# Keys innermost in the state of layer 0, and the queries of layer 1 woven between its v units

## The chip, the cores and the metric

The kernel runs on one core of a Trainium2 chip. Its time is the device time of one execution in microseconds (us), the median of several runs. The core's engines run side by side and meet at semaphores: TensorE (PE; its weight loads are shown apart as PEld), VectorE (DVE), ScalarE (ACT), GpSimd (POOL) and SyncE (SP), which issues the DMA transfers.

## The reference, cut to what matters

Two transformer layers work on x of shape (8, 1024, 128). The change touches the attention of each, and both are linear attentions.

Layer 0, 16 heads of 8 key and 8 value dimensions:

```python
Q, K = relu(rope(h @ wq)), relu(rope(h @ wk))
kv_cumsum = cumsum(einsum('blhd,blhm->blhdm', K, v), axis=1)
k_cumsum  = cumsum(K, axis=1)
out = einsum('blhd,blhdm->blhm', Q, kv_cumsum) / (einsum('blhd,blhd->blh', Q, k_cumsum)[..., None] + EPS)
```

Layer 1, 64 heads of 64, where for each token the heads are the sequence:

```python
q, k, v = relu(x @ Wq) * SCALE, relu(x @ Wk), x @ Wv
kv  = einsum('bsid,bsjd->bsdj', k, v)
out = einsum('bsid,bsdj->bsij', q, kv) / (einsum('bsid,bsd->bsi', q, k.sum(axis=2))[..., None] + EPS)
out = out.reshape(b, s, 64 * 64) @ Wo + bo
```

As kv is indexed by a feature of k and a head j of v and k is summed, the kernel multiplies v by the key sums ks and then needs, per token, one 64x64 product of q and the scaled v.

## The kernel before

The 8192 rows are 64 tiles of 128 tokens, worked on in 32 pairs. The functions run one after the other: modulation, `layer0`, `layer1_attention`, `layer1_ffn`. Each engine has its own instruction list, written out in order by hand; `X.mark` and `X.wait` are semaphore increments and waits.

**`layer0`.** For each pair n and tile t in it: POOL makes the products of keys and values `kv` (16 heads x 8 keys x 9, the ninth "value" a 1 that gives the denominator) in `multiply` (L417); PE sums them over the tokens with a triangular matrix (L572) and adds the state of the tile before (L574) in three PSUM banks of 6, 5 and 5 heads; ACT copies the banks to `cum` (L497). Queries times `cum` gives `prod`: tile 0 on DVE in `product` (L687), tile 1 on POOL in `attend` (L425). DVE then sums `prod` over the 8 keys in `reduce` (L691). The layout is heads, keys, values, values innermost, so the operand of the reduction is `"p h d m -> p h m d"`, with a step of 9 floats along the summed axis.

The order of DVE in a round is: norm of pair n+2, rotation of n+1, `product` of n, gate of n-1 from `y_ps` (L721), `reduce(n, 0)`, `add_x` (L661), statistics and `scale` of the second norm (L642), `reduce(n, 1)`, denominators, `o` (L743), third norm, `y` (L654). POOL's order is: `rotate` (L407), `multiply` tile 0, `attend`, `multiply` tile 1, `bias` (L430), `w_lo` (L448).

**`layer1_attention`.** A round g of the loop over pairs is a list of places from `places(g)`. Each place is a unit of PE work in one of three slots of the PSUM ring (two banks each): "k", "v" and "q" units project 512 columns of the weights (8 heads) with 12 matmuls (L1114 to L1116), "att" places multiply v and q of six or seven tokens (L1145), "ks" and "turn" fold the key sums and transpose h. PE may begin a unit when the unit three places before has been evacuated (`acquire`). Before the change a round reads:

```
att0 att1 ks0 k0 k1 att2 att3 k2 k3 att4 att5 k4 k5 att6 att7 k6 att8 att9
v0 v1 v2 v3 v4 v5 v6 v7   q0 q1 q2 q3 q4 q5 q6 q7   k7 turn2
```

A v unit is evacuated by DVE (four instructions, L1254); a q unit half by ACT (two of L1036, the even heads) and half by DVE (two of L1262, the odd heads), into `qa`; a k unit by DVE (L1237, L1240; after k7 also L1244 and L1245). `qa` holds also the attention output of the pair before, which the output projection reads: four blocks of 16 heads (`output`, L1159, 64 recorded matmuls each), set behind the units in `WO_AFTER` on PE, here v2, v3, v5 and v6. After the fourth, ACT copies the output to `gated` (L1053), PE transposes it (`turn_back`, L1168) after q0, and DVE adds the residual (`residual`, L1282 and L1285) after q2.

Of the kernel before, what the change touches and what calls it, by code (L numbers as in the profile page):

```python
# [293 lines left out]
def layer0(nc, inputs, mods, next_w, w_hi, w_lo, out):  # L294
# [15 lines left out]
    with s.stack:  # L310
# [10 lines left out]
        rotated = sb("l0_rotated", [P, 2, 2 * D])  # L321
        qk = sb("l0_qk", [P, 2, 2, 2 * D])
        v1 = sb("l0_v1", [P, 2, 2, H0, V0])
        kv = sb("l0_kv", [P, 2, 2, H0, D0, V0])
        cum = sb("l0_cum", [P, 2, H0, D0, V0])
        prod = sb("l0_prod", [P, 2, H0, D0, V0])
        nd = sb("l0_numden", [P, 2, H0, V0])
        den, rden = sb("l0_den", [P, 2, H0]), sb("l0_rden", [P, 2, H0])
        o, oT = sb("l0_o", [P, 2, D]), sb("l0_oT", [P, 2, P])
# [28 lines left out]

        def products(t, par):

            flat = "p h d m -> p (h d) m"
            return (prod[:, t].rearrange(flat), cum[:, t].rearrange(flat), qk[:, par, t, 0:D].unsqueeze(2).to_broadcast([P, D, V0]))

        with nc.Block() as block:

# [26 lines left out]
            @block.gpsimd  # L392
            def _(pool):
                pool.memset(eps[:, :], EPS_LN)
                pool.memset(v1[:, :, :, :, :], 1.0)
                pool.memset(cum[:, 1], 0.0).then_inc(ready, 1)
                qk_done.give_ahead(pool)
                cum_ps_done.give_ahead(pool)
                rotated_done.give_ahead(pool)
                sums_done.give_ahead(pool)  # L400
                y_done.give_ahead(pool)
                pool.wait_ge(loaded, LOADS * 16)

                def rotate(n, par):
                    raw_done.wait(pool, n + 1)
                    rotated_done.wait(pool, n)
                    straight_done.mark(pool.tensor_tensor(  # L407
                        straight[:, :, :].rearrange("p t (g d) -> p t g d", d=D0),
                        raw[:, par].rearrange("p t (g d) -> p t g d", d=D0),
                        cos_sb[:, bass.ds(n * 2, 2), :].unsqueeze(2).to_broadcast([P, 2, 2 * H0, D0]), ALU.mult))  # L410

                def multiply(n, par, tiles=range(2)):
                    qk_done.wait(pool, n + 1)
                    cum_ps_done.wait(pool, 6 * (n - 1))
                    for t in tiles:
                        k = qk[:, par, t, D:2 * D].rearrange("p (h d) -> p h d", d=D0)
                        kv_done.mark(pool.tensor_tensor(  # L417
                            kv[:, par, t], k.unsqueeze(3).to_broadcast([P, H0, D0, V0]),
                            v1[:, par, t].unsqueeze(2).to_broadcast([P, H0, D0, V0]), ALU.mult))

                def attend(n, par):
                    cum_done.wait(pool, 6 * n + 6)
                    sums_done.wait(pool, 2 * n)
                    dst, sums, q = products(1, par)
                    prod_done[1].mark(pool.tensor_tensor(dst, sums, q, ALU.mult))  # L425

                def bias(n):
                    x1_done.wait(pool, n + 1)
                    y_done.wait(pool, n)
                    biased_done.mark(pool.tensor_tensor(  # L430
                        biased[:, :, :], x1[:, :, :], consts[:, M0_BIAS2, :].unsqueeze(1).to_broadcast([P, 2, D]), ALU.add))

                rotate(0, 0)
                multiply(0, 0)

                def body(i, b):
                    n = i * RING + b
                    if in_range(i, b + 1, RING):
                        rotate(n + 1, (b + 1) % 2)
# [12 lines left out]

            @block.scalar
            def _(act):
# [37 lines left out]
                def sums(n, t):  # L492
                    prod_done[t].wait(act, n)
                    for k in range(BANKS):
                        heads, width = bank(k)
                        cum_ps_done.wait(act, 6 * n + 3 * t + k + 1)
                        cum_done.mark(act.copy(cum[:, t, heads].rearrange("p h d m -> p (h d m)"), cum_ps[:, k, 0:width]))  # L497

                def attended(n):
                    oT_ps_done.wait(act, n + 1)  # L500
# [40 lines left out]
            def _(pe):  # L541
# [24 lines left out]
                def sums(n, t, par):  # L566
                    kv_done.wait(pe, 2 * n + t + 1)
                    for k in range(BANKS):
                        heads, width = bank(k)

                        cum_done.wait(pe, 6 * n + 3 * t + k - 3 + 1)
                        pe.matmul(cum_ps[:, k, 0:width], upto_sb[:, :],  # L572
                                  kv[:, par, t, heads].rearrange("p h d m -> p (h d m)"), start=True, stop=False)
                        cum_ps_done.mark(pe.matmul(  # L574
                            cum_ps[:, k, 0:width], last_sb[:, :],
                            cum[:, 1 - t, heads].rearrange("p h d m -> p (h d m)"), start=False, stop=True))

                def attended(n):
                    o_done.wait(pe, n + 1)
# [33 lines left out]
            def _(dve):  # L613
# [74 lines left out]

                def reduce(n, t):
                    prod_done[t].wait(dve, n + 1)  # L690
                    sums_done.mark(dve.tensor_reduce(nd[:, t], prod[:, t].rearrange("p h d m -> p h m d"), AX.X, ALU.add))  # L691

                A, B1, B2, C = 3, 1, 2, 8

# [85 lines left out]
def layer1_attention(nc, x, w_hi, w_lo, wo, mods, ident, fold, out):  # L780
# [17 lines left out]
    NB = len(BATCHES)  # L798
    W = DH + 1
    LAST = PAIRS - 1  # L800
    WO_AFTER = (2, 3, 5, 6)
    WO_BLOCK = HEADS // len(WO_AFTER)


    def places(g):
# [15 lines left out]
                seq += [("k", u) for u in range(keys, upto)]  # L821
                keys = upto
        if loop or g < LAST:
            seq += [("v", u) for u in range(UNITS)]
            seq += [("q", u) for u in range(UNITS)]
            if loop or g + 2 <= LAST:
                seq.append(("k", UNITS - 1))
            if loop or g + 3 <= LAST:
# [3 lines left out]
    ROUND = len(places(0))  # L832
    assert ROUND == len(places(-1)) and ROUND % 3 == 0
    EVERY = ("att", "ks", "turn", "k0", "v", "q", "k")
    BY = {"act": ("att", "ks", "q"), "dve": ("att", "turn", "k0", "v", "k", "q"), "pe": EVERY}

    def count(by, g, n):

# [11 lines left out]
    with s.stack:  # L850
# [87 lines left out]
        with nc.Block() as block:  # L938
# [80 lines left out]
            def _(act):  # L1019
# [12 lines left out]
                def queries(g, n, u):  # L1032
                    unit_ready(act, g, n)
                    for par, ab, ps in pieces(g, n):
                        if par == 0:
                            last = act.activation(qa[half(ab), :, heads_of(u, par), :].rearrange("p t c s -> p c t s"), ps,  # L1036
                                                  ACT.Relu, scale=SCALE)
                    evac["act"].mark(last)

                def key_sums(g, n):  # L1040
# [19 lines left out]
                def body(g, odd):  # L1060
                    for n, (w, u) in plan(g):
# [6 lines left out]
                            if isinstance(g, int) and g < 0:  # L1068
                                key_column(g)
                        elif w == "q":  # L1070
                            if u == 0 and (not isinstance(g, int) or g >= 0):
                                copy_output(g)
                            queries(g, n, u)
                        elif w == "turn":
# [10 lines left out]
            def _(pe):  # L1085
# [46 lines left out]
                def attend(g, n, k):  # L1132
                    t0, m = batch(k)
                    if k == 0:

                        wait_evacuated(pe, "act", g - 1, at(g - 1, "q", UNITS - 1))
                        wait_evacuated(pe, "dve", g - 1, at(g - 1, "q", UNITS - 1))
                        ks_col_done.wait(pe, g + 1)
                    acquire(g, n)
                    settle(pe, pe_settled)  # L1140
# [30 lines left out]
                def body(g, odd):  # L1171
                    for n, (w, u) in plan(g):
# [6 lines left out]
                        else:  # L1179
                            project(g, n, w, u, odd)  # L1180
                        if not isinstance(g, int) or g >= 0:
                            if w == "v" and u in WO_AFTER:
                                output(g, WO_AFTER.index(u))
                            if isinstance(g, int) and g == LAST and (w, u) == ("att", NB - 1):
                                for k in range(len(WO_AFTER)):
                                    output(g, k)
                                turn_back(g)
                            if (w, u) == ("q", 0):
                                turn_back(g)

                body(-1, 1)
# [3 lines left out]
            def _(dve):  # L1195
# [58 lines left out]
                        last = dve.tensor_tensor(v[half(ab), :, heads_of(u, par), :].rearrange("p t c s -> p c t s"), ps, scale, ALU.mult)  # L1254
                    evac["dve"].mark(last)

                def queries(g, n, u):

                    unit_ready(dve, g, n)
                    for par, ab, ps in pieces(g, n):  # L1260
                        if par == 1:
                            last = dve.tensor_scalar(qa[half(ab), :, heads_of(u, par), :].rearrange("p t c s -> p c t s"), ps,  # L1262
                                                     0.0, SCALE, ALU.max, ALU.mult)
                    evac["dve"].mark(last)

                def attend(g, n, k):

                    t0, m = batch(k)
# [23 lines left out]
                def body(g, odd):  # L1292
                    link.start(steps_of(-1) + (sum(steps_of(r) for r in range(g)) if isinstance(g, int) else g * steps_of(g))
                               if not isinstance(g, int) or g >= 0 else 0)
                    after = None if isinstance(g, int) and g < 0 else ("q", 2) if has(g, 1) else places(g)[-1]
                    for n, (w, u) in plan(g):
                        if w == "att":
                            attend(g, n, u)
                        elif w == "v":
                            values(g, n, u)  # L1300
                        elif w == "q":
                            queries(g, n, u)
                        elif w in ("k", "k0"):
                            keys(g, n, u, pair_of(w, u, g, odd))
                        elif w == "turn":
# [5 lines left out]
                            residual(g)  # L1311
                        if has(g, 3) and (w, u) == ("v", 3):
                            measure(g + 3)
                        if has(g, 3) and (w, u) == ("v", 6):
                            normalise(g + 3)
                    assert link.n == steps_of(g), (link.n, steps_of(g))

# [816 lines left out]
```

How the kernel before makes its waits and increments, by code:

```python
    def wait(self, engine, count):  # L97
        if not isinstance(count, int) or count + self.ahead > 0:
            engine.wait_ge(self.sem, count + self.ahead)
# [44 lines left out]
    def wait(self, count):  # L145
        self.engine.wait_ge(self.sem, count)
# [12 lines left out]
    def then(self, instruction):  # L159
        self.n += 1
        instruction.then_inc(self.sem, 1)
        self.engine.wait_ge(self.sem, self.base + self.n)
# [30 lines left out]
            @block.sync  # L193
            def _(sp):
                for layer, (c, w) in enumerate(((L0_c, L0_wmod), (L1_c, L1_wmod))):
                    sp.dma_start(cT[:, layer, :], c).then_inc(loaded, 16)
                    sp.dma_start(wmod[:, layer, :], w).then_inc(loaded, 16)
                for n, row in enumerate((L0_ln_g, L0_ln_b, L1_bo, L1_ln2_g, L1_ln2_b)):
                    sp.dma_start(rows[:, n, :], row.rearrange("(a d) -> a d", a=1).to_broadcast([P, D])).then_inc(loaded, 16)
                next_inputs.start(sp)
                sp.wait_ge(tiles_done, 1)
                sp.dma_start(mods.rearrange("m p d -> p m d"), tile[:, 0:M_COUNT, :]).then_inc(stored, 16)
                sp.wait_ge(stored, 16)
# [1 line left out]
            @block.scalar  # L205
            def _(act):
                act.wait_ge(loaded, 9 * 16)
                act.activation(cneg[:, :, :], cT[:, :, :], ACT.Exp, scale=-1.0).then_inc(exp_done, 1)
# [1 line left out]
            @block.tensor  # L210
            def _(pe):
                pe.wait_ge(silu_done, 1)
                for layer in range(2):
                    for half, width in ((0, 512), (1, 256)):
```

## Time and profile before

| | |
|---|---|
| median of 3 runs | 3347.2 us (3344.03 to 3348.34) |
| the profiled execution | 3344.94 us, span 3343.1 us |
| busy share of the span | PE 85%, PEld 73%, DVE 84%, ACT 32%, POOL 26% |
| `layer0` | first product on DVE at 55.2 us, last at 629.2 us |
| `layer1_attention` | first projection of PE at 686 us, last att matmuls at 2751 us |

A row of the timeline is a start, a length, an engine and line, the operation with what it writes and reads, and a count; in brackets stands the idle time before it and what ended it. Equal neighbours are merged into one row. A matmul's length includes the way through the array: distances between starts tell how fast they follow each other.

### The profile page before, as it was taken

The page shows a single profiled execution, that of the slowest core. Times are in us where ns is not written, and L with a number is a line of the kernel's source. Part 1 is how long each engine was busy: PE and PEld are TensorE (multiplying, and loading weights), DVE is VectorE, ACT ScalarE, POOL GpSimd, SP SyncE. Part 2 cuts the span into 40 slices and gives each one's busy share as a digit, 9 for nine tenths or more (in the row PEclk, how much of TensorE's full clock was granted, in tenths as well). Part 3 has the DMA queues.
Part 4 walks back from the last instruction along what each step waited for, and adds up shares of the span by engine and source line. Part 5 has one row for each costly group of instructions (what it writes and reads, how often), then busy time and mean ns, then how long its engine had stood idle before and what let it go on. Part 6 is the DMA issues. An engine that isn't in the chain of part 4 may idle for free. (4 is left out here: it accounts for less than half of the span.)

```text
span 3343.1 us, 92216 instructions
## 1 busy us (share of the span) xinstructions
PE 2846.0 (85%) x37618; PEld 2449.5 (73%) x37618; DVE 2808.3 (84%) x5724; ACT 1057.5 (32%) x2488; POOL 875.3 (26%) x920
## 2 busy tenths in 40 slices
PE   4767677369999999999999999999999985888876
PEld 2333333269998998999899899899989985788622
DVE  5999999778888888888888888888888873777599
ACT  2333333212233223223222322322322232555344
POOL 3555556302111111211111111121111121222166
PEclk8888878789999999999999999999999998989899
DMA  2000000210000000000000000000000002111133
GB/s 56 24 26 24 26 23 23 52 31 7 7 8 10 7 7 12 7 7 10 9 7 7 12 7 7 11 8 7 10 9 7 5 9 83 39 38 39 40 98 85
DMA packets 104354, 75.41 MB, mean 23 GB/s; under 512 B 8384, under 2 KB 101312, under 8 KB 103872
## 3 DMA queue, kind: packets, MB, share of 16 engines
q1 hardware_dynamic: 104000, 70.19, 7.4%
q8 instruction: 282, 4.62, 0.6%
q14 instruction: 72, 0.59, 0.1%
HBM read 48.21 MB, written 21.95 MB: 21 GB/s over the span
## 5 line engine op out<-in xcount | busy, mean ns | idle before, releaser
L1114 PE MATMUL l_ring<-l_hT_hi,l_w_hi 128*128 128x256 f32 x3072 | 905.4, 295 | 37.6 <-DVE l_qa L1262 21.6
L1115 PE MATMUL l_ring<-l_hT_lo,l_w_hi 128*128 128x256 f32 x3072 | 859.9, 280 | 0.0
L1116 PE MATMUL l_ring<-l_hT_hi,l_w_lo 128*128 128x256 f32 x3072 | 859.7, 280 | 0.0
L1254 DVE TENSOR_TENSOR l_v<-l_ring,l_ks 64x512 f32<-64x512 f32 x1024 | 706.1, 690 | 138.7 <-PE l_ring L1116 124.1
L1005 POOL TENSOR_TENSOR l_qa<-l_qa,l_rden 128x384 f32<-128x384 f32 (+1 forms) x320 | 279.2, 883 | 1373.4 <-ACT l_qa L1030 1308.8
L1114 PEld LDWEIGHTS l_ring<-l_hT_hi,l_w_hi 128*128 128x128 f32 x3072 | 578.5, 188 | 80.8 <-ACT l_qa L1036 27.0
L1115 PEld LDWEIGHTS l_ring<-l_hT_lo,l_w_hi 128*128 128x128 f32 x3072 | 580.0, 189 | 0.1
L1116 PEld LDWEIGHTS l_ring<-l_hT_hi,l_w_lo 128*128 128x128 f32 x3072 | 579.3, 189 | 0.0
L1159 PE MATMUL l_o_ps<-l_qa,l_wo 64*128 64x128 f32 x8192 | 492.9, 272 | 1.9 <-DVE l_qa L1277 1.9
L1159 PEld LDWEIGHTS l_o_ps<-l_qa,l_wo 64*128 64x128 f32 x8192 | 469.1, 186 | 18.6 <-issue 2.1
L1036 ACT ACTIVATE l_qa<-l_ring 64x512 f32<-64x512 f32 x512 | 321.0, 627 | 196.4 <-PE l_ring L1116 193.3
L1262 DVE TENSOR_SCALAR l_qa<-l_ring 64x512 f32<-64x512 f32 x512 | 355.8, 695 | 11.3
L1145 PE MATMUL l_ring<-l_v,l_qa 64*64 64x65 f32 x16384 | 302.4, 224 | 47.8 <-DVE l_qa L1262 35.8
L1145 PEld LDWEIGHTS l_ring<-l_v,l_qa 64*64 64x64 f32 x16384 | 276.5, 136 | 75.8 <-issue 59.6
L1240 DVE SCALAR_TENSOR_TENSOR l_ksum<-l_ring,l_ksum 128x1024 f32<-128x1024 f32 x224 | 274.3, 1224 | 36.7 <-PE l_ring L1116 32.6
L1053 ACT COPY l_gated<-l_o_ps 128x256 f32<-128x256 f32 x32 | 11.9, 373 | 788.6 <-PE l_o_ps L1159 788.6
L1029 ACT ACTIVATE l_rden<-l_ring,l_eps_att 128x6 f32<-128x6 f32 (+1 forms) x320 | 85.4, 267 | 458.9 <-PE l_ring L1145 449.8
L417 POOL TENSOR_TENSOR l_kv<-l_qk,l_v 128x1152 f32<-128x1152 f32 x64 | 178.1, 2783 | 104.4 <-ACT l_qk L490 88.3
L572 PE MATMUL l_cum_ps<-l_kv,l_upto 128*128 128x360 f32 (+1 forms) x384 | 196.3, 599 | 8.5 <-POOL l_kv L417 4.5
L1277 DVE TENSOR_TENSOR l_qa<-l_ring,l_rden 128x384 f32<-128x384 f32 (+1 forms) x320 | 187.2, 585 | 11.3
L574 PE MATMUL l_cum_ps<-l_cum,l_last 128*128 128x360 f32 (+1 forms) x384 | 181.6, 559 | 0.0
L1030 ACT COPY l_qa<-l_ring 128x384 f32<-128x384 f32 (+1 forms) x320 | 168.5, 526 | 0.0
(214 smaller groups left out, 3653.6 us busy)
## 6 DMA issues: line engine op xcount, KB each, us to landing
l_staged<-L_wqkv SPq DMA_DIRECT2D x32, 192.0 KB, 2.4
l_x<-x SPq DMA_DIRECT2D x64, 64.0 KB
x<-l_y SPq DMA_DIRECT2D x64, 64.0 KB
l_h<-x SPq DMA_DIRECT2D x64, 64.0 KB
l_xres<-x SPq DMA_DIRECT2D x64, 64.0 KB
l_wo<-L_wo SPq DMA_DIRECT2D x2, 2048.0 KB, 17.5
x<-l_xres SPq DMA_DIRECT2D x64, 64.0 KB
fa_x<-x SPq DMA_DIRECT2D x64, 64.0 KB
```

Source lines behind the costliest of these rows:

```text
L572: pe.matmul(cum_ps[:, k, 0:width], upto_sb[:, :], kv[:, par, t, heads].rearrange("p h d m -> p (h d m)"), start=True, stop=False)
L1005: last = pool.tensor_tensor(part, part, rden[:, k, 1, 0:m].unsqueeze(2).to_broadcast([P, m, HEADS]), ALU.mult)
L1036: last = act.activation(qa[half(ab), :, heads_of(u, par), :].rearrange("p t c s -> p c t s"), ps, ACT.Relu, scale=SCALE)
L1114: pe.matmul(ps[:, c], w_hi[:, cols], hi, start=True, stop=False)
L1115: pe.matmul(ps[:, c], w_hi[:, cols], lo, start=False, stop=False)
L1116: last = pe.matmul(ps[:, c], w_lo[:, cols], hi, start=False, stop=True)
L1145: last = pe.matmul(ps[half(sub), ab, t], qa[half(ab), t0 + t, :, sub], v[half(ab), t0 + t, :, sub], start=True, stop=True)
L1159: last = pe.matmul(o_ps[:, sub, 0:P], wo_sb[half(sub), j, :], qa[half(sub), :, j, :], start=j == 0, stop=j == HEADS - 1)
L1240: last = dve.scalar_tensor_tensor(acc, ps, 0.0, acc, ALU.max, ALU.add)
L1254: last = dve.tensor_tensor(v[half(ab), :, heads_of(u, par), :].rearrange("p t c s -> p c t s"), ps, scale, ALU.mult)
L1262: last = dve.tensor_scalar(qa[half(ab), :, heads_of(u, par), :].rearrange("p t c s -> p c t s"), ps, 0.0, SCALE, ALU.max, ALU.mult)
L1277: evac["dve"].mark(dve.tensor_tensor(qa[:, t0:t0 + m, :, 0], ps[:, :, 0:DH], rden[:, k, 0, 0:m].unsqueeze(2).to_broadcast([P, m, HEADS]), ...
```

## The change

In `layer0` the buffers `kv`, `cum` and `prod` are laid out heads, values, keys, with the 8 keys innermost. Every product and copy has as many elements as before; in `multiply` now the value operand is the one that is repeated along the innermost axis and the key operand repeats along the middle one, in `products` the query operand repeats along the middle axis, and the reduction reads neighbours.

In `layer1_attention`:

- The list of v and q units of a round becomes v0 v1 v2 v3 q0 q1 v4 q2 q3 v5 q4 q5 v6 q6 v7 q7.
- The output blocks stand behind v2, q0, q2 and q4, each ahead of the q units that overwrite the heads it reads.
- All four evacuations of a q unit are ACT's (L1036); DVE's `queries` (L1262) is gone, and with it DVE's part in freeing those slots.
- ACT's copy of the output (L1053) stands ahead of q5's evacuation, PE's transposes of it behind v6, DVE's residual behind v7, and the normalisation for pair g+3 behind v5 instead of v6.
- The round before the loop keeps its order (q0 k0 q1 k1 ...), with ACT evacuating the q units alone.

```diff
-        kv = sb("l0_kv", [P, 2, 2, H0, D0, V0])
-        cum = sb("l0_cum", [P, 2, H0, D0, V0])
-        prod = sb("l0_prod", [P, 2, H0, D0, V0])
+        kv = sb("l0_kv", [P, 2, 2, H0, V0, D0])
+        cum = sb("l0_cum", [P, 2, H0, V0, D0])
+        prod = sb("l0_prod", [P, 2, H0, V0, D0])
...
-            flat = "p h d m -> p (h d) m"
-            return (prod[:, t].rearrange(flat), cum[:, t].rearrange(flat), qk[:, par, t, 0:D].unsqueeze(2).to_broadcast([P, D, V0]))
+            q = qk[:, par, t, 0:D].rearrange("p (h d) -> p h d", d=D0)
+            return prod[:, t], cum[:, t], q.unsqueeze(2).to_broadcast([P, H0, V0, D0])
...
-                            kv[:, par, t], k.unsqueeze(3).to_broadcast([P, H0, D0, V0]),
-                            v1[:, par, t].unsqueeze(2).to_broadcast([P, H0, D0, V0]), ALU.mult))
+                            kv[:, par, t], k.unsqueeze(2).to_broadcast([P, H0, V0, D0]),
+                            v1[:, par, t].unsqueeze(3).to_broadcast([P, H0, V0, D0]), ALU.mult))
...
-                    sums_done.mark(dve.tensor_reduce(nd[:, t], prod[:, t].rearrange("p h d m -> p h m d"), AX.X, ALU.add))
+                    sums_done.mark(dve.tensor_reduce(nd[:, t], prod[:, t], AX.X, ALU.add))
...
-    WO_AFTER = (2, 3, 5, 6)
+    WO_AFTER = (("v", 2), ("q", 0), ("q", 2), ("q", 4))
...
-            seq += [("v", u) for u in range(UNITS)]
-            seq += [("q", u) for u in range(UNITS)]
+            seq += [("v", 0), ("v", 1), ("v", 2), ("v", 3), ("q", 0), ("q", 1), ("v", 4), ("q", 2), ("q", 3), ("v", 5), ("q", 4),
+                    ("q", 5), ("v", 6), ("q", 6), ("v", 7), ("q", 7)]
...
-    BY = {"act": ("att", "ks", "q"), "dve": ("att", "turn", "k0", "v", "k", "q"), "pe": EVERY}
+    BY = {"act": ("att", "ks", "q"), "dve": ("att", "turn", "k0", "v", "k"), "pe": EVERY}
...
                     for par, ab, ps in pieces(g, n):
-                        if par == 0:
-                            last = act.activation(qa[half(ab), :, heads_of(u, par), :].rearrange("p t c s -> p c t s"), ps,
-                                                  ACT.Relu, scale=SCALE)
+                        last = act.activation(qa[half(ab), :, heads_of(u, par), :].rearrange("p t c s -> p c t s"), ps,
+                                              ACT.Relu, scale=SCALE)
...
-                            if u == 0 and (not isinstance(g, int) or g >= 0):
+                            if u == 5 and (not isinstance(g, int) or g >= 0):
                                 copy_output(g)
...
-                            if (w, u) == ("q", 0):
+                            if (w, u) == ("v", 6):
                                 turn_back(g)
...
-                    after = None if isinstance(g, int) and g < 0 else ("q", 2) if has(g, 1) else places(g)[-1]
+                    after = None if isinstance(g, int) and g < 0 else ("v", 7) if has(g, 1) else places(g)[-1]
...
-                        if has(g, 3) and (w, u) == ("v", 6):
+                        if has(g, 3) and (w, u) == ("v", 5):
                             normalise(g + 3)
```

## Rows read from the trace of the kernel before

**Rows 1.** Busy time by engine in stretches (start:end, then busy us, clock, DMA).

```profile
200.00:400.00 200.00, 136.20 (x382) 74.11 (x380) 193.33 (x386) 64.35 (x177) 114.86 (x64) 0.84 0.09 25
...
1007.00:1071.00 64.00, 61.48 (x1062) 58.58 (x1062) 56.31 (x99) 18.65 (x41) 10.32 (x13) 1.00 0.03 9
```

**Rows 2.** Timeline of DVE in `layer0`, one round from product to product.

```profile
331.37 1.35 DVE L687 TENSOR_TENSOR l_prod<-l_cum,l_qk 128x1152 f32<-128x1152 f32 x1
333.24 0.42 DVE L721 TENSOR_TENSOR l_x<-l_y_ps,l_mods 128x256 f32<-128x256 f32 x1 [0.52 <-PE l_y_ps L589]
...
335.69 1.53 DVE L661 TENSOR_TENSOR l_x<-l_x 128x256 f32<-128x256 f32 x1
...
338.19 2.01 DVE L642 SCALAR_TENSOR_TENSOR l_scaled<-l_x,l_mean_var,l_mods 128x128 f32<-128x128 f32 x2
340.12 2.18 DVE L691 TENSOR_REDUCE l_numden<-l_prod 128x144 f32<-128x1152 f32 x1
...
350.32 1.35 DVE L687 TENSOR_TENSOR l_prod<-l_cum,l_qk 128x1152 f32<-128x1152 f32 x1
```

**Rows 3.** Timeline of POOL in the same round.

```profile
331.56 3.24 POOL L417 TENSOR_TENSOR l_kv<-l_qk,l_v 128x1152 f32<-128x1152 f32 x1 [3.38 <-PE l_cum_ps L574]
334.77 2.18 POOL L425 TENSOR_TENSOR l_prod<-l_cum,l_qk 128x1152 f32<-128x1152 f32 x1
336.90 2.40 POOL L417 TENSOR_TENSOR l_kv<-l_qk,l_v 128x1152 f32<-128x1152 f32 x1
339.28 0.77 POOL L430 TENSOR_TENSOR l_biased<-l_x,l_mods 128x256 f32<-128x256 f32 x1
```

**Rows 4.** Instructions by line: duration ns min/median/max, first and last start.

```profile
L661 DVE TENSOR_TENSOR l_x<-l_x x32: 414/1830/2247, 70.6 to 645.9; 128x256 f32<-128x256 f32 x32
...
L407 POOL TENSOR_TENSOR l_straight<-l_raw,l_cos x32: 1258/1312/1715, 41.2 to 610.9; 128x512 f32<-128x512 f32 x32
```

**Rows 5.** Groups by line: two reductions of 512 floats in the second layer's FFN.

```profile
L1845 DVE TENSOR_REDUCE fb_of_batch<-fb_chosen 128x8 f32<-128x512 f32 x1 | 1.1, 1078 | 0.0
...
L1836 DVE TENSOR_REDUCE fb_gate<-fb_gates 128x64 f32<-128x512 f32 x1 | 0.7, 686 | 0.0
```

**Rows 6.** Timeline of PE in one round of `layer1_attention`.

```profile
1011.06 0.36 PE L1114 MATMUL l_ring<-l_hT_hi,l_w_hi 128*128 128x256 f32 x1 [0.29 <-DVE l_qa L1277]
...
1028.51 0.38 PE L1114 MATMUL l_ring<-l_hT_hi,l_w_hi 128*128 128x256 f32 x1
1032.94 3.85 PE L1159 MATMUL l_o_ps<-l_qa,l_wo 64*128 64x128 f32 x64
...
1042.11 0.39 PE L1114 MATMUL l_ring<-l_hT_hi,l_w_hi 128*128 128x256 f32 x1
1045.13 3.85 PE L1159 MATMUL l_o_ps<-l_qa,l_wo 64*128 64x128 f32 x64
...
1054.28 0.39 PE L1114 MATMUL l_ring<-l_hT_hi,l_w_hi 128*128 128x256 f32 x1
1057.22 0.38 PE L1168 MATMUL l_o_ps<-l_ident,l_gated 128*128 128x128 f32 x2
1057.35 0.37 PE L1114 MATMUL l_ring<-l_hT_hi,l_w_hi 128*128 128x256 f32 x1
...
1075.26 0.36 PE L1114 MATMUL l_ring<-l_hT_hi,l_w_hi 128*128 128x256 f32 x1 [0.29 <-DVE l_qa L1277]
```

**Rows 7.** Timeline of DVE at the end of that round.

```profile
1056.00 2.80 DVE L1254 TENSOR_TENSOR l_v<-l_ring,l_ks 64x512 f32<-64x512 f32 x4 [1.03 <-PE l_ring L1116]
1058.83 4.28 DVE L1262 TENSOR_SCALAR l_qa<-l_ring 64x512 f32<-64x512 f32 x6
1063.13 0.42 DVE L1282 TENSOR_TENSOR l_gated<-l_o_ps,l_mods 128x256 f32<-128x256 f32 x1
...
1064.05 7.14 DVE L1262 TENSOR_SCALAR l_qa<-l_ring 64x512 f32<-64x512 f32 x10
```

**Rows 8.** Instructions by line: ACT's share of the query evacuation.

```profile
L1036 ACT ACTIVATE l_qa<-l_ring x512: 591/626/725, 724.6 to 2736.2; 64x512 f32<-64x512 f32 x171
```

More of the change, by code:

```diff
@@ L496, in sums @@
                         cum_ps_done.wait(act, 6 * n + 3 * t + k + 1)
-                        cum_done.mark(act.copy(cum[:, t, heads].rearrange("p h d m -> p (h d m)"), cum_ps[:, k, 0:width]))
+                        cum_done.mark(act.copy(cum[:, t, heads].rearrange("p h m d -> p (h m d)"), cum_ps[:, k, 0:width]))
                 def attended(n):
@@ L572, in sums @@
                         pe.matmul(cum_ps[:, k, 0:width], upto_sb[:, :],
-                                  kv[:, par, t, heads].rearrange("p h d m -> p (h d m)"), start=True, stop=False)
+                                  kv[:, par, t, heads].rearrange("p h m d -> p (h m d)"), start=True, stop=False)
                         cum_ps_done.mark(pe.matmul(
                             cum_ps[:, k, 0:width], last_sb[:, :],
-                            cum[:, 1 - t, heads].rearrange("p h d m -> p (h d m)"), start=False, stop=True))
+                            cum[:, 1 - t, heads].rearrange("p h m d -> p (h m d)"), start=False, stop=True))
                 def attended(n):
@@ L1136, in attend @@
                         wait_evacuated(pe, "act", g - 1, at(g - 1, "q", UNITS - 1))
-                        wait_evacuated(pe, "dve", g - 1, at(g - 1, "q", UNITS - 1))
+                        wait_evacuated(pe, "dve", g - 1, at(g - 1, "v", UNITS - 1))
                         ks_col_done.wait(pe, g + 1)
@@ L1181, in body @@
                         if not isinstance(g, int) or g >= 0:
-                            if w == "v" and u in WO_AFTER:
-                                output(g, WO_AFTER.index(u))
+                            if (w, u) in WO_AFTER:
+                                output(g, WO_AFTER.index((w, u)))
                             if isinstance(g, int) and g == LAST and (w, u) == ("att", NB - 1):
@@ L1255, in values @@
                     evac["dve"].mark(last)
[L1257 to L1264, printed above, removed]
                 def attend(g, n, k):
@@ L1300, in body @@
                             values(g, n, u)
-                        elif w == "q":
-                            queries(g, n, u)
                         elif w in ("k", "k0"):
```

## The prediction, made before the change was run

> **What bounds the kernel now.** I looked first at the busy time of the engines by stretch. DVE works 193.3 of 200 us in `layer0`, so that stage goes at DVE's pace; in `layer1_attention` PE works 61.5 of 64.0 us, with DVE at 56.3 close behind [rows 1]. PE's granted clock is 1.00 there, its upper level of 2.4 GHz, so no clock is left to win in that stage. The two halves of the change lie one in each stage, and I read each from one round of the timeline.
>
> `layer0`: a round lasts 350.32 - 331.37 = 18.95 us on DVE, with one wait of 0.52 for PE in it [rows 2]. But DVE's busy time hides a second bound. The addition of x (L661) takes 1.53 us here and 0.41 at its shortest [rows 2, 4]. It ends at 337.22, 0.27 after POOL's product ended at 336.95; of the pair L642 the last ends at 340.20, 0.15 after POOL's bias at 340.05 [rows 2, 3]. Instructions of DVE with two operands in SBUF stand still while POOL works. POOL's own 3.24 us product began at 331.56, inside DVE's product (331.37 to 332.72), and took 0.84 more than its sibling's 2.40 [rows 2, 3]. So from the product P = 331.37 to the end of L642 at P + 8.83 DVE mostly follows POOL: product 1.35, then POOL 2.1 (what is left of kv), 2.1, 2.4 and 0.8 to 340.05, P + 8.68. Only from there on does DVE set the pace.
>
> `layer1_attention`: a round, first k unit to first k unit, lasts 1075.26 - 1011.06 = 64.20 us [rows 6]. PE has no wait up to v7 at 1054.28, 43.22 us after k0. DVE takes v7 up at 1056.00, 1.72 later, and from there runs to the evacuation that releases the next k0 without a gap: 1075.26 - 1056.00 = 19.26 us, in which PE waits [rows 6, 7]. A round is 43.22 + 1.72 + 19.26: PE's part, then DVE's part.
>
> **The change part by part: `layer0`.** The reduction reads 1152 floats with a step of 9 in 2.18 us [rows 2]. The same instruction over 512 floats costs 1078 ns with a step of 8 (its input is `"p t e -> p e t"`) and 686 with neighbours [rows 5]: 0.77 ns per float for the step. For 1152 that is 0.88; DVE's product of 1152 neighbours takes 1.35, which would make it 0.83. I take 0.85, two times in a round, 64 in all.
>
> The second reduction (340.12) lies in the part that DVE sets: its 0.85 counts in full. The first (between 333.24 and 335.69) does not. In this round it would end at 334.84, and the addition behind it meets POOL's second product, begun at 334.77; its end stays 337.22 and nothing is won. In rounds without the wait for PE the reduction ends at about P + 1.35 + 0.34 + 1.2 = P + 2.9, before POOL's first product ends at P + 3.43. The addition then slips in between two POOL instructions, as it does at 336.95 today, and the two instructions of L642 end behind POOL's second and third product instead of the third and the bias. That ends them near P + 8.4 instead of 8.83: 0.43. I take this for half of the rounds: 0.85 + 0.2 = 1.05 a round, 32 rounds, -34 us.
>
> If the two engines merely shared bandwidth, both reductions would count, 2 x 0.85 x 32 = 54 us; -54 is the far bound. The Trainium skill (SBUF — State Buffer, Who interferes with whom) says that the pair of ports which DVE and GpSimd share is an exclusive lock and that a DVE instruction with two SBUF inputs contends with a GpSimd one that reads SBUF; by that rule, and the trace agrees with the ends 0.27 and 0.15 us behind POOL's, the sum for this stage is -27 to -41.
>
> POOL's three products a round have the same 1152 elements and no step above one, only other repeats. No row shows these forms at this size. The nearest row on one side is the present price, 2.18 and 2.40; on the other is L407, whose second operand repeats in the middle over runs of 8: 512 elements in 1.31 [rows 4]: the line from L430 (256 in 0.77) to L425 (1152 in 2.18) [rows 3] gives 1.17 for 512, so such a form costs 12% more. I take no change; 12% is 0.28 each, and as the three stand in the chain of POOL above, 0.28 x 3 x 32 = +27. PE's and ACT's operands stay whole runs of 360 or 432 floats: nothing, also because PE works 136 and ACT 64 of 200 us [rows 1].
>
> **`layer1_attention`.** PE's part grows: seven q units (q0 to q6) and the transposes now stand ahead of v7. Three units take 1032.94 - 1028.51 = 4.43 with the hand-over at their ends, two take 1045.13 - 1042.11 = 3.02: 1.41 a unit; the transposes take 1057.35 - 1057.22 = 0.13 [rows 6]. 7 x 1.41 + 0.13 = 10.00. The four output blocks are all ahead of v7 as before. DVE's part shrinks by its sixteen query instructions, 4.28 + 7.14 = 11.42 [rows 7]; the residual (0.92, 1063.13 to 1064.05) stays in it, now right behind v7, as does k7. Net -1.42 a round; the 31 rounds that have q units give -44 us.
>
> This needs three covers. First, ACT evacuates four of 0.626 [rows 8], 2.5 us a unit, where DVE and ACT had 1.43 side by side. The tightest place is v7, which takes q5's slot: PE asks 3 x 1.41 + 0.13 = 4.36 after q5's start, ACT is done 1.41 + 0.3 + 2.5 = 4.21 after it. The cover is 0.15; without it PE waits, on the path. q2 after q0 and q3 after q1 have an output block (3.8) between them and room. Second, v units four slots apart: v6 is done by DVE 1.72 + 2.80 = 4.52 after its start, and q7, which takes its slot, asks at 4.36: a wait of 0.16 that falls behind v7, where PE has time. Third, ACT's output copy stands ahead of q5's evacuation and waits for the fourth block, but q5 itself comes on PE behind that block: 0.37 us against 1.41, free; q5 is all that queues behind it, and the transposes come a unit later. The next att0 waits for ACT's q7, done 1.72 + 2.5 = 4.2 after q7's start, PE gets there after 3.2: a wait of 1 us (1.1 today), but DVE's chain over k7, its sums and the turned h is later and sets ks and k0. The measure and normalise steps on DVE find it idle between v units. No DMA is added or moved past another; SP's store waits for `y_done`, which comes later by some us in a round of 63 and is waited for by nobody until the next round. In the round before the loop PE's pair of units (2 x 1.41) is already as long as DVE's (1.43 + 1.25): 0, at best a few us.
>
> Bounds: all of PE's idle time is 64.0 - 61.5 = 2.5 a round, -78 us. On the other side, q units at 1.51 each with a hand-over, 0.7, and a wait at v7 of 0.3 leave -0.4, -13 us.
>
> **Sum.** Profiled execution 3344.9 (span 3343.1 and 1.8 around it), 2.3 under the median of the runs, 3347.2, and inside their scatter. 3344.9 - 34 - 44 = 3267.
>
> **Rivals.** (a) The reduction does not get faster, since something else makes it 2.18, or POOL's products get 12% dearer, which eats most of it: `layer0` gives 0 to -7, the time is 3294 to 3301. Against it stand the two reductions of 512. (b) The weave gives little: hand-overs and ring waits appear between the mixed units; with -13 there, 3298. For it: the cover of 0.15 at v7. (c) Both reductions count and PE's idle time nearly vanishes: -54 - 78, 3213. For it: PE would be the only bound left; against: the tail over v7, residual, k7 is still DVE's. (d) The other side: POOL pays for the values repeated innermost. One mechanism: each of its three products in a round becomes x us longer and DVE's two-operand instructions wait behind them, 96x in all. It decides from 96x > 78, x = 0.81 us, a third of a product of 2.40. At x = 1 the time is 3267 + 96 = 3363. Against it: all steps of its operands are 0 or 1, as now. The change does what it says in all of them; that it is hidden everywhere has no support, as each half shortens a chain I followed.
>
> **Chances.** Forecast 0.62, own range 3248 to 3287; (a) 0.12; (b) 0.14; (c) 0.06; (d) 0.03, and 0.03 for a mixture of (a) and (b) that ends within 0.2%. 0.2% is 6.7 us, about what a measurement of this kernel can tell from no change. Faster 0.94, same 0.03, slower 0.03. The range goes to 3230 below, half way to (c), and to 3305 above, past (a) and (b).
>
> **What would show it.** L691 at 1.3 to 1.4 us (step one); L417 and L425 at their lengths; rounds of `layer0` of 17.5 to 18.1 us between products, with L661 in some of them beginning before POOL's L425. In `layer1_attention` rounds of 62.6 to 63.0 us, no L1262, L1036 x4 at 2.5 us, PE without a wait from k0 to v7 and DVE without a gap from v7 to the release of k0. The prediction is wrong if PE waits for ACT's L1036 before v7, if L417 is longer than 2.7, or if the round ends on another chain.

## The result and the profile after

| | before | after |
|---|---|---|
| median | 3345.61 us (4 runs, 3343.30 to 3348.34) | 3271.24 us (4 runs, 3270.99 to 3273.57) |
| profiled execution, span | 3344.94, 3343.1 | 3270.99, 3269.2 |
| busy: PE, DVE, ACT, POOL | 85%, 84%, 32%, 26% | 87%, 74%, 42%, 27% |

The ratio is 0.9779, 95% interval 0.9762 to 0.9796. The forecast was 3267 with a range of 3230 to 3305.

First the busy time by stretch, which answers to [rows 1]; the second stretch is one round and a little of `layer1_attention`.

```profile
200.00:400.00 200.00, 141.60 (x396) 76.77 (x396) 193.85 (x418) 68.03 (x188) 122.58 (x67) 0.86 0.09 27
976.00:1039.00 63.00, 61.13 (x1063) 58.34 (x1062) 45.49 (x85) 28.66 (x58) 10.50 (x14) 1.00 0.03 8
```

DVE is as busy in `layer0` as before, at 418 instructions in 200 us instead of 386: part of its "work" is standing still. In layer 1 it fell from 56 to 45 us a round, while PE stayed at 61.

The round of `layer0` on DVE, against [rows 2]:

```profile
299.18 1.35 DVE L687 TENSOR_TENSOR l_prod<-l_cum,l_qk 128x1152 f32<-128x1152 f32 x1
300.45 0.42 DVE L721 TENSOR_TENSOR l_x<-l_y_ps,l_mods 128x256 f32<-128x256 f32 x1
300.78 1.34 DVE L691 TENSOR_REDUCE l_numden<-l_prod 128x144 f32<-128x1152 f32 x1
302.04 0.80 DVE L661 TENSOR_TENSOR l_x<-l_x 128x256 f32<-128x256 f32 x1
...
303.79 3.86 DVE L642 SCALAR_TENSOR_TENSOR l_scaled<-l_x,l_mean_var,l_mods 128x128 f32<-128x128 f32 x2
307.58 1.34 DVE L691 TENSOR_REDUCE l_numden<-l_prod 128x144 f32<-128x1152 f32 x1
...
316.94 1.35 DVE L687 TENSOR_TENSOR l_prod<-l_cum,l_qk 128x1152 f32<-128x1152 f32 x1
```

and POOL beside it, against [rows 3]:

```profile
299.37 3.19 POOL L417 TENSOR_TENSOR l_kv<-l_qk,l_v 128x1152 f32<-128x1152 f32 x1 [3.38 <-ACT l_qk L490]
302.52 2.81 POOL L425 TENSOR_TENSOR l_prod<-l_cum,l_qk 128x1152 f32<-128x1152 f32 x1
305.28 2.23 POOL L417 TENSOR_TENSOR l_kv<-l_qk,l_v 128x1152 f32<-128x1152 f32 x1
307.47 0.76 POOL L430 TENSOR_TENSOR l_biased<-l_x,l_mods 128x256 f32<-128x256 f32 x1
```

The reductions take 1.34 instead of 2.18, a round 316.94 - 299.18 = 17.76 instead of 18.95. The addition L661 ends at 302.84, 0.28 behind the end of POOL's first product: it has got in ahead of the second, which is on record from 302.52 and lasts 2.81, where it lasts 2.62 when nothing gets in. The two L642 then last 3.86 us, until 307.65, 0.14 behind the end of POOL's third product. Every fourth round is different, and lasts 18.45:

```profile
334.71 1.35 DVE L687 TENSOR_TENSOR l_prod<-l_cum,l_qk 128x1152 f32<-128x1152 f32 x1
336.89 0.42 DVE L721 TENSOR_TENSOR l_x<-l_y_ps,l_mods 128x256 f32<-128x256 f32 x1 [0.83 <-PE l_y_ps L589]
...
338.49 2.46 DVE L661 TENSOR_TENSOR l_x<-l_x 128x256 f32<-128x256 f32 x1
```

DVE waits 0.83 for PE, so the addition is ready at 338.49, after POOL has begun its second product at 338.06, and stands still until that one ends. From first to last product the layer takes 598.40 - 55.40 = 543.0 us, where it was 573.9.

Minimum, median and maximum of the instructions, against [rows 4] and [rows 8]. First the two POOL products before the change:

```profile
L417 POOL TENSOR_TENSOR l_kv<-l_qk,l_v x64: 2215/2406/3412, 45.0 to 619.2; 128x1152 f32<-128x1152 f32 x64
L425 POOL TENSOR_TENSOR l_prod<-l_cum,l_qk x32: 2167/2178/2522, 56.1 to 634.6; 128x1152 f32<-128x1152 f32 x32
```

then after it:

```profile
L691 DVE TENSOR_REDUCE l_numden<-l_prod x64: 1339/1342/1354, 56.8 to 608.4; 128x144 f32<-128x1152 f32 x64
L417 POOL TENSOR_TENSOR l_kv<-l_qk,l_v x64: 2168/2352/3353, 45.0 to 590.1; 128x1152 f32<-128x1152 f32 x64
L425 POOL TENSOR_TENSOR l_prod<-l_cum,l_qk x32: 2610/2804/2916, 56.3 to 604.1; 128x1152 f32<-128x1152 f32 x32
L661 DVE TENSOR_TENSOR l_x<-l_x x32: 427/803/2612, 69.3 to 614.7; 128x256 f32<-128x256 f32 x32
L1035 ACT ACTIVATE l_qa<-l_ring x1024: 597/624/652, 692.6 to 2662.4; 64x512 f32<-64x512 f32 x171
```

POOL's product of queries and state, L425, got longer, 2.61 instead of 2.17 at its shortest. The products of keys and values did not; at their shortest they lost 0.05.

The round of layer 1, PE first [rows 6], then DVE's end of it [rows 7]. The lines have numbers one to ten lower than before.

```profile
976.32 0.36 PE L1113 MATMUL l_ring<-l_hT_hi,l_w_hi 128*128 128x256 f32 x1 [0.29 <-DVE l_qa L1267]
...
1028.21 0.38 PE L1167 MATMUL l_o_ps<-l_ident,l_gated 128*128 128x128 f32 x2
1028.34 0.37 PE L1113 MATMUL l_ring<-l_hT_hi,l_w_hi 128*128 128x256 f32 x1
...
1035.76 1.98 PE L1144 MATMUL l_ring<-l_v,l_qa 64*64 64x65 f32 x112 [0.95 <-ACT l_qa L1035]
1038.16 0.67 PE L1122 MATMUL l_ring<-l_ksum,l_fold 128*128 128x256 f32 x2 [0.42 <-DVE l_hT_lo L1227]
1039.12 0.36 PE L1113 MATMUL l_ring<-l_hT_hi,l_w_hi 128*128 128x256 f32 x1 [0.29 <-DVE l_qa L1267]
```

```profile
1028.41 2.80 DVE L1253 TENSOR_TENSOR l_v<-l_ring,l_ks 64x512 f32<-64x512 f32 x4 [3.85 <-PE l_ring L1115]
1031.45 2.80 DVE L1253 TENSOR_TENSOR l_v<-l_ring,l_ks 64x512 f32<-64x512 f32 x4 [0.25 <-PE l_ring L1115]
1034.28 0.42 DVE L1272 TENSOR_TENSOR l_gated<-l_o_ps,l_mods 128x256 f32<-128x256 f32 x1
...
1035.09 1.22 DVE L1239 SCALAR_TENSOR_TENSOR l_ksum<-l_ring,l_ksum 128x1024 f32<-128x1024 f32 x1
```

1039.12 - 976.32 = 62.80 us, where it was 64.20. DVE takes v7 up at 1031.45, 55.13 after k0 (forecast 43.22 + 10.00 + 1.72 = 54.94), and k0 comes 7.67 later (forecast 19.26 - 11.42 = 7.84).

### The profile page after: what moved, and what is told of

It is laid out like the page before. It is cut to its first block and busy times, and to the rows that moved or that the text cites. A ratio compares the mean times of both kernels' runs of the same rounds, so it can differ in the third digit from the quotient of the medians.

```text
span 3269.2 us, 91992 instructions
## 1 busy us (share of the span) xinstructions
PE 2828.9 (87%) x37618; PEld 2435.9 (75%) x37618; DVE 2418.3 (74%) x5212; ACT 1374.5 (42%) x3000; POOL 887.4 (27%) x920
## 5 line engine op out<-in xcount | busy, mean ns | idle before, releaser
L1035 ACT ACTIVATE l_qa<-l_ring 64x512 f32<-64x512 f32 x1024 | 637.7, 623 | 621.4 <-PE l_ring L1115 612.4
L1144 PE MATMUL l_ring<-l_v,l_qa 64*64 64x65 f32 x16384 | 295.7, 224 | 40.0 <-ACT l_qa L1035 31.8
L417 POOL TENSOR_TENSOR l_kv<-l_qk,l_v 128x1152 f32<-128x1152 f32 x64 | 172.0, 2688 | 103.9 <-ACT l_qk L490 101.5
L463 ACT ACTIVATE l_std<-l_mean_var,l_eps 128x2 f32<-128x2 f32 x96 | 28.4, 296 | 320.9 <-DVE l_mean_var L636 320.9
L1962 PE MATMUL fc_e_ps<-f_w,fc_y1T 128*128 128x512 f32 x256 | 122.6, 628 | 37.8 <-DVE fc_acc L1988 36.9
```

Source lines behind the costliest of these rows:

```text
L1144: last = pe.matmul(ps[half(sub), ab, t], qa[half(ab), t0 + t, :, sub], v[half(ab), t0 + t, :, sub], start=True, stop=True)
```

## The experiments

Ten kernels were run, each beside the kernel before, whose medians were 3345.0 to 3347.4. Times are medians, a round is the distance from product to product in `layer0` and from one copy of the key sums by ACT (L1058 before, L1057 after, the "ks copy") to the next in layer 1.

| kernel | median us | ratio to before (95%) | layer0 round | layer 1 round |
|---|---|---|---|---|
| before | 3347.30 | | 18.94 | 64.20 |
| after | 3271.24 | 0.9779 (0.9762 to 0.9796) | 17.77, each fourth 18.45 | 62.80 |
| l0_only | 3317.27 | 0.9918 (0.9905 to 0.9932) | 17.76, each fourth 18.44 | 64.28 |
| l1_only | 3304.49 | 0.9874 (0.9859 to 0.9889) | 18.94 | 62.77 |
| weave_split | 3373.80 | 1.0082 (1.0067 to 1.0098) | 17.76 | 65.80, some 66.7 |
| no_weave | 3529.34 | 1.0541 (1.0522 to 1.0560) | 17.77 | 71.7 |
| first_stepped | 3289.02 | 0.9832 (0.9819 to 0.9846) | all 18.45 | 62.81 |
| second_stepped | 3300.75 | 0.9863 (0.9848 to 0.9878) | 18.61, each fourth 19.28 | 62.80 |
| attend_repeat | 3257.52 | 0.9733 (0.9719 to 0.9746) | 17.32, some 18.0 | 62.79 |
| residual_early | 3258.42 | 0.9739 (0.9726 to 0.9753) | 17.77 | 62.30 |
| scale_between | 3234.90 | 0.9661 (0.9647 to 0.9674) | 16.78, each fourth 17.96 | 62.35 |
| rotate_ahead | 3242.48 | 0.9685 (0.9672 to 0.9698) | 17.4, some 16.8 | 62.30 |

The ratios stand as recorded with their intervals; a quotient of two medians can differ from them by up to 0.0008. A half interval of 0.0014 is about 4.5 us, and part of that scatter lies where no edit reaches. From the last ks copy to the end, mostly the second layer's FFN, the five traces with the new layer 1 as it stands in the full change last 648.3 (the full change), 648.8, 651.2, 655.7 and 655.8 us, at a granted clock of 0.91 in the first and 0.89 in the last two, `second_stepped` and `first_stepped`:

```profile
2620.80:3269.20 648.40, 513.22 (x3693) 398.14 (x3693) 445.53 (x1412) 286.11 (x685) 212.27 (x316) 0.91 0.18 55
2631.90:3287.70 655.80, 525.98 (x3693) 409.30 (x3693) 446.27 (x1412) 286.74 (x685) 212.68 (x316) 0.89 0.18 54
```

For edits in layer 0 the distance from its first to its last product is therefore the better measure: before 573.9, after and `l0_only` 543.0, `first_stepped` 558.1, `second_stepped` 570.1, `attend_repeat` 528.7, `residual_early` 543.0, `scale_between` 517.4, `rotate_ahead` 525.7.

**Each layer alone.** `l0_only` has the new `layer0` and the old `layer1_attention`, `l1_only` the reverse.

> Only the layout of layer 0 is changed; layer 1 is as before. If the parts add up as the trace says (the stretch between first and last product is 30.9 us shorter), the time is 3345.6 - 31 = 3315, with rounds of 17.8 us and a few of 18.45. If instead the layout were worth the full 2 x 0.85 x 32 = 54, it would be 3291; if it were worth nothing and layer 1 had given all, 3345.

> Only the order and the engines of layer 1's queries are changed. By rounds of 62.8 instead of 64.2 us (31 of them) 3345.6 - 44 = 3302; the trace of the full change has 48.7 less in 30 rounds but 2.7 more each in the round before the loop and in the last one, 3345.6 - 43 = 3302. Rival: the gain depends on the changed time of layer 0 by chance of the clock, then 3295 or 3310.

Measured: 30.0 us under the medians of before from layer 0, 42.8 from layer 1, together 72.8; the full change has 74.4 against its own runs of before. The parts add up. The far rivals (54 in layer 0, or a gain that hangs on the clock) are out.

**Order and engine of the queries.** `weave_split` gives DVE its half of each q unit back, in the new order:

```diff
+                        if par == 0:
+                            last = act.activation(qa[...], ps, ACT.Relu, scale=SCALE)
...
+                        elif w == "q":
+                            queries(g, n, u)
```

> The full change, but half of each query unit is evacuated by DVE again, in the new order. If the gain comes from taking DVE's query instructions out of its run from v7 to the next k0, that run gets 1.2 (q6's half ahead of v7) + 1.43 (q7's half) longer: rounds of 65.4 us, time 3271 + 31 x 2.6 = 3352, slower than before in layer 1. If the order alone brings the gain, rounds stay at 62.8 to 63.4 and the time at 3271 to 3290.

`no_weave` leaves ACT all of q, and takes the old order:

```diff
-            seq += [("v", 0), ("v", 1), ("v", 2), ("v", 3), ("q", 0), ("q", 1), ...
+            seq += [("v", u) for u in range(UNITS)] + [("q", u) for u in range(UNITS)]
```

> The full change, but with the old order: v0 to v7, then q0 to q7, all of q on ACT, output blocks, copy, transposes and residual where they were. If ACT's 2.5 us a unit must be spread between v units, eight in a row bound the round: 8 x 2.53 from 1.7 us after q0 instead of 8 x 1.5, and the next k0 comes 4.7 us later than before the change: rounds of 68.9, time 3315 + 31 x 4.7 = 3460. If relief of DVE were enough, 3271 to 3300.

Each half of layer 1's edit alone loses: 3374 and 3529. Both kernels have the new layout of layer 0 as well, so against `l0_only` they lose 57 and 212 us. `weave_split` has the forecast form, with q6's half ahead of v7 and q7's half behind the residual in DVE's last run:

```profile
1042.01 2.80 DVE L1254 TENSOR_TENSOR l_v<-l_ring,l_ks 64x512 f32<-64x512 f32 x4
1044.83 1.40 DVE L1262 TENSOR_SCALAR l_qa<-l_ring 64x512 f32<-64x512 f32 x2
1046.27 2.80 DVE L1254 TENSOR_TENSOR l_v<-l_ring,l_ks 64x512 f32<-64x512 f32 x4
...
1050.02 1.40 DVE L1262 TENSOR_SCALAR l_qa<-l_ring 64x512 f32<-64x512 f32 x2
```

The round is 3.0 longer than after the change where 2.6 was expected, and some are 3.9 longer. PE waits longer for DVE behind v7 here, and its clock falls, as it does not in the rounds of the full change:

```profile
1040.00:1051.00 11.00, 8.39 (x68) 7.73 (x66) 10.25 (x16) 4.68 (x7) 0.00 (x0) 1.00 0.01 2
1051.00:1055.00 4.00, 3.30 (x113) 3.26 (x114) 3.81 (x8) 0.86 (x3) 0.22 (x1) 0.57 0.20 53
```

All but a few rounds have such a stretch, and it is longer in seven of the eight that last 66.6 to 66.8 us. `no_weave` was expected at 3460 and is 69 us slower still. Its ACT runs all eight units without a gap, as expected (32 instructions in one row):

```profile
1057.35 20.18 ACT L1034 ACTIVATE l_qa<-l_ring 64x512 f32<-64x512 f32 x32 [2.65 <-PE l_ring L1114]
```

What I had left out is what PE's waits do to its clock:

```profile
1060.00:1075.00 15.00, 10.29 (x77) 9.07 (x75) 0.70 (x1) 14.67 (x24) 0.00 (x0) 1.00 0.07 19
1075.00:1080.00 5.00, 2.62 (x83) 2.44 (x87) 2.44 (x5) 3.45 (x8) 0.00 (x0) 0.65 0.09 26
1080.00:1085.00 5.00, 5.00 (x65) 4.70 (x58) 2.64 (x6) 1.61 (x5) 1.89 (x2) 0.66 0.02 3
...
1077.79 3.31 PE L1143 MATMUL l_ring<-l_v,l_qa 64*64 64x65 f32 x112 [2.18 <-ACT l_qa L1034]
```

PE, held up by ACT, works 10.3 of 15 us; then its granted clock falls to a mean of 0.65 of 2.4 GHz (that is, to 1.2 GHz for a part of the stretch), and the first att matmuls take 3.31 instead of 1.98. The four rounds of `no_weave` without the fall last 69.4 (forecast 68.9), the five with a shorter one 70.7, the other twenty 71.6 to 71.9.

**Which reduction counts.** In `first_stepped` and `second_stepped` one of the two reductions reads in steps of nine:

```diff
+                    summed = (prod[:, t] if t != 0 else prod[:, t].rearrange("p h m d -> p h (m d)").rearrange("p h (d m) -> p h m d", d=D0))
+                    sums_done.mark(dve.tensor_reduce(nd[:, t], summed, AX.X, ALU.add))
```

> The full change, but the reduction of tile 0 reads its 1152 floats in steps of nine again (it then sums other elements, so the output is not the reference's; the work is the same). It stands ahead of the addition that waits for GpSimd. If the waits behind POOL swallow most of it, as forecast, it costs 0 to 0.45 a round, 3271 + 0 to 14; if DVE's own pace were the bound there it would cost 0.85 x 32 = 27, 3298.

> The same for the reduction of tile 1 alone, which stands in the part of the round that DVE sets: 0.85 x 32 = 27 us, 3298, by the forecast. If layer 0 were bound by POOL as a whole, nothing, 3271.

The second costs 29.5 us by the medians and 27.1 between first and last product, 0.84 in every round. The first costs 17.8 by the medians and 15.1 between the products, where I had expected 0 to 14. It is a step, not a length: once past the start every round of `first_stepped` is the long kind, 18.45, since the addition always comes too late. 21 rounds of 17.77 became 18.45, 0.68 x 21 = 14.

**POOL's dearer product.** `attend_repeat` repeats each query over nine neighbours again:

```diff
-                    dst, sums, q = products(1, par)
+                    flat = "p h m d -> p (h m d)"
+                    dst, sums = (x[:, 1].rearrange(flat).rearrange("p (k m) -> p k m", m=V0) for x in (prod, cum))
+                    q = qk[:, par, 1, 0:D].unsqueeze(2).to_broadcast([P, D, V0])
```

> The full change, but POOL's product of queries and state (L425) repeats each query over nine neighbours, as before the change (other pairs of elements are multiplied, so the output is not the reference's; count and type are the same). The trace has this product at 2.61 us alone instead of 2.17. If it is the lost repeat along the innermost axis (both operands are now read element by element) it goes back to 2.17, and as it stands in POOL's chain, which DVE waits for, 0.44 x 32 = 14 us come back: 3257. If the product got longer through what DVE does beside it, it stays at 2.6 and the time at 3271.

```profile
L427 POOL TENSOR_TENSOR l_prod<-l_cum,l_qk x32: 2172/2357/2475, 56.8 to 590.7; 128x1152 f32<-128x1152 f32 x32
```

It is 2.17 again at its shortest, and the round 0.45 shorter: 3257.52, 13.7 us less (14.4 between the products), as expected. So the 0.44 is the price of reading both operands element by element on POOL. The edit also writes the operands with one dimension less, but that is not it: L417 after the change has as many dimensions as L425 and one repeated operand, and takes 2.17. The 0.44 lies in full on the chain that DVE follows.

**The residual out of DVE's last run.**

```diff
-                            if (w, u) == ("v", 6):
+                            if (w, u) == ("q", 5):
                                 turn_back(g)
...
-                    after = ... ("v", 7) if has(g, 1) ...
+                    after = ... ("q", 5) if has(g, 1) ...
```

> The full change, with PE's transposes behind q5 instead of v6 and DVE's residual between v5's normalisation and v6, where DVE is idle 3.85 us. The forecast says that DVE's run from v7 to the next k0 sets the round: it loses 0.92, until ACT's q7 and the turned h take over as the last ones; by their times in the trace k0 can come 0.5 to 0.7 earlier: 31 x 0.6 = 18 us, 3253. If the round is set by PE alone, 3271.

3258.42, 12.8 less, 0.50 a round. In its round DVE does the residual while it would wait for v6, and k7 follows v7:

```profile
1026.21 0.42 DVE L1272 TENSOR_TENSOR l_gated<-l_o_ps,l_mods 128x256 f32<-128x256 f32 x1 [2.66 <-PE l_o_ps L1167]
1026.67 0.42 DVE L1275 TENSOR_TENSOR l_xres<-l_xres,l_gated 128x256 f32<-128x256 f32 x1
1027.63 5.63 DVE L1253 TENSOR_TENSOR l_v<-l_ring,l_ks 64x512 f32<-64x512 f32 x8 [0.53 <-PE l_ring L1115]
1033.51 1.22 DVE L1239 SCALAR_TENSOR_TENSOR l_ksum<-l_ring,l_ksum 128x1024 f32<-128x1024 f32 x1 [0.25 <-PE l_ring L1115]
...
1034.92 1.97 PE L1144 MATMUL l_ring<-l_v,l_qa 64*64 64x65 f32 x112 [1.11 <-DVE l_ksum L1239]
```

DVE's run set the round; 0.92 was taken out of it and 0.50 came through. What ends PE's wait now is k7's evacuation, done at 1034.73, or ACT's of q7, done at 1034.66; from its att product at 1034.92 PE goes to the next k0 without a wait. Which of the two holds it was not tested.

**A reduction under a wait.** `scale_between` is `residual_early` with the second reduction of layer 0 between the two L642:

```diff
-                        norm1.scale()
+                        norm1.scale([0])
                     reduce(n, 1)
+                    if has_c:
+                        norm1.scale([1])
```

> The early residual, and in layer 0 the second reduction put between the two instructions of L642 (tile 0, then the reduction, then tile 1). Today the second L642 stands still behind POOL's third product while a reduction, which has one operand in SBUF and doesn't stand still, waits behind it. If that is so the reduction's 1.26 us go under the wait: 1.2 a round where the addition slips in early, 0.8 elsewhere, about 1.1 x 32 = 35 us: 3258 - 35 = 3223. If the waits of L642 are not the path but DVE's work is, nothing: 3258.

`rotate_ahead` moves POOL's rotation as well:

```diff
-                        rotate(n + 1, (b + 1) % 2)
                         multiply(n + 1, (b + 1) % 2, [0])
...
+                    if in_range(i, b + 2, RING):
+                        rotate(n + 2, b % 2)
                     hi_done.wait(pool, n + 1)
```

> As scale_between, and POOL's rotation (L407) moved ahead of w_lo (L448), into POOL's idle time behind the bias, so that the second L654 of y no longer waits for it (1.0 us a round). If only the length of POOL's work beside y counted, 3223 - 32 = 3191. By the way these instructions stand still for each other, the rotation then meets the two-operand L654 of the second norm and costs up to 1.0 there: 3223 plus or minus 10.

`scale_between` is at 3234.90, the fastest of all, 23.5 under `residual_early` by the medians and 25.6 between first and last product (35 expected). The reduction runs while POOL's third product works; the second L642 still waits for the rest of it:

```profile
292.54 1.68 DVE L642 SCALAR_TENSOR_TENSOR l_scaled<-l_x,l_mean_var,l_mods 128x128 f32<-128x128 f32 x1
294.14 1.34 DVE L692 TENSOR_REDUCE l_numden<-l_prod 128x144 f32<-128x1152 f32 x1
295.41 0.99 DVE L642 SCALAR_TENSOR_TENSOR l_scaled<-l_x,l_mean_var,l_mods 128x128 f32<-128x128 f32 x1
```

That is worth 0.99 a round, and 0.48 in each fourth, where 1.2 and 0.8 were expected. `rotate_ahead` is 7.6 slower than it (8.3 between the products), inside what was expected of instructions that stand still for each other. The gain is there and is given back further on:

```profile
305.70 1.31 DVE L657 SCALAR_TENSOR_TENSOR l_y<-l_scaled,l_rstd,l_biased 128x128 f32<-128x128 f32 x2
...
312.07 0.42 DVE L724 TENSOR_TENSOR l_x<-l_y_ps,l_mods 128x256 f32<-128x256 f32 x1 [0.67 <-PE l_y_ps L591]
```

The pair of y takes 1.31 where it took 2.33 after the change; but DVE then reaches the gate sooner than PE's output, waits for it in every round but the first, mostly 0.3 to 2.0 us, and the addition comes too late in most. The rotation did not meet the L654 of the second norm, as I had thought, but the end of the second L642.

## Why the prediction was right

The time, 3271.2, lies 4 us above the forecast of 3267, and both stages are bound as the prediction says. That it is so near owes something to luck, in each stage.

**Layer 1, forecast -44, measured alone -42.8.** Both terms of the round held: PE's part grew by 55.13 - 43.22 - 1.72 = 10.19 (forecast 10.00), DVE's run shrank by 11.59 (11.42). The round is 1.40 shorter by its median, and PE has no wait between k0 and v7, so the cover of 0.15 at v7 was enough. Rival (b) is out, and `weave_split` and `no_weave` show why each half of the edit needs the other: ACT's 2.5 us a unit fits only where PE's output blocks and v units lie between, and DVE's relief pays only in its last run.

The number of rounds was too high, and luck made up for it. Of the 31 intervals between ks copies 29 are full rounds; 29 x 1.40 is 41, not 44. The last interval gains nothing (55.95, was 55.91), and the first, which takes in the round before the loop, lasts 71.23 where it lasted 68.58. Still the 31 together are 44.5 shorter in the traces, since four rounds of the trace before are long, 65.0 to 66.7, together 6.4 over their median against 1.2 after. (From the second copy to the last 47.2 are gained, not the 48.7 that stand in an expectation above, and 1.3 are lost behind the last one.) What makes these long is not shown, but for the one of 66.7, in which PE's clock fell (granted clock 0.83 from 1200 to 1210 us, at 1.00 in [rows 1]).

The first interval goes by PE's clock. Here are the full change and `first_stepped`, which has the same layer 1:

```profile
672.10:743.30 71.20, 59.25 (x889) 56.00 (x887) 52.36 (x86) 28.11 (x57) 8.46 (x11) 0.95 0.01 4
687.30:756.00 68.70, 56.71 (x889) 53.44 (x889) 52.36 (x87) 28.24 (x57) 8.50 (x11) 1.00 0.01 4
```

Where the granted clock is 1.00 the interval lasts 68.7 or 68.8 with the new layer 1 (four traces), at 0.93 to 0.95 it lasts 69.5 to 71.2 (four traces). The old layer 1 did not pay: 68.58 at 0.95 before, 68.46 at 1.00 in `l0_only`.

**Layer 0, forecast -34, measured -30.9 between first and last product, -30.0 alone.** The reduction's price was right (0.84 measured, 0.85 forecast from two reductions of 512). That its second instance counts in full was right (27.1 between the products in `second_stepped`). Two terms were mis-sized, by 9 us of gain and 14 us of cost, and it is luck that they nearly cancel:

- The step "POOL's three products: I take no change". Two of them did not change (2.17 against 2.22), the third, L425, costs 0.44 more, 14.4 us in sum. My interpolation mixed forms: L430 and L407 read both operands element by element, L425 repeated one of them nine times. Kept apart, L430's 0.77 for 256 and L407's 1.26 at its shortest for 512 go on, at 1.9 ns a float, to 2.5 for 1152, near the 2.61 that came. The Trainium skill (GPSIMD Engine Reference, Elementwise — side-by-side cycle accounting) gives about 2.6 cycles an element for a two-input `tensor_tensor`, as the two inputs share the read port in turn; at its 1.2 GHz that is an estimate of 2.50 us for 1152. The trace is near it for L425 after the change, 2.61, and below it for the products with a repeated operand, 2.17 to 2.22.
- The step "0.43 in half of the rounds" for the first reduction. The addition slips in early in three of four rounds, and against a round where it comes late it saves 0.68. That is 15.1 us by `first_stepped` instead of 6.

With both put right the sum is -27.1 (second reduction) - 15.1 + 14.4 = -27.8. The remaining 3 us are about what the other two POOL products of a round give, 64 in all and 0.05 shorter at their shortest: 3 us. That is an estimate; no run took them by themselves.

**The standing still.** The reading on which both rest held. In the steady rounds after the change L661 is 0.5 to 0.8 or 2.3 to 2.6 by whether it is ready before POOL's next product begins, and `scale_between` used it: a reduction never grew beside POOL (1339 to 1354 ns, all 64), while the L642 around it did. The Trainium skill (SBUF — State Buffer, Who interferes with whom) says that a `tensor_reduce` never contends for the shared ports on this chip; the trace agrees.

**The rivals.** (a) is out in its first half, since L691 is at 1.34. Its second half came in part: not all of POOL's products got 12% dearer, but one of three got 20% dearer, and that took 14 us where (a) put 27. (c) is out, as the gain, 74 us, is little over half of it, and so is (d): the product that it suspected, of repeated values, did not get dearer.

## What to carry to other kernels

- Where two engines take turns in an order written by hand, split the round at the instruction where one takes over from the other, and sum each part by itself. An edit counts by what it adds to one part and takes from the other; its halves alone can both lose (57 and 212 us here, where the whole wins 43).
- In these traces a DVE instruction with two operands in SBUF waits for the POOL product that is running (L661: 0.43 at its shortest, 2.46 when it waits), and a reduction, with one such operand, does not (1.34 throughout). Put the reduction into that time; and look at what a faster instruction ahead of it does to who comes first.
- For POOL count the operands that are read element by element. A layout that helps DVE's reduction (1.34 instead of 2.18) can take a repeated operand from POOL (2.61 instead of 2.17).

## What the runs showed of the hardware

- POOL's product of 1152 floats: 2.17 to 2.22 us with one operand repeated innermost, in each of three layouts, 2.61 with none.
- DVE's sum over steps of nine floats: 2.18 us for 1152, 1.34 for neighbours.
- An instruction of DVE that stands still gets in between two products that POOL has queued without a gap, and ends 0.14 to 0.3 us after the first; POOL's second product is then on record as 0.19 longer (2.81 instead of 2.62).
- PE's clock: in `no_weave` it fell from 2.4 to 1.2 GHz for part of nearly every round, after PE had worked 10.3 of 15 us; in `weave_split` it fell in most rounds, after PE had worked 8.4 of 11 us; in the full change, where PE's longest wait in a round is 0.95, it stayed at 1.00 in the stretch of 63 us shown. Waits put on PE cost more than their length: 71.7 us a round of `no_weave` with the fall, 69.4 without.
